# Patch embedding, per-token head attention and four experts on one core: attention and experts put in one block, the first row loads, the second tile's weight loads and two weight splits moved

**Trace summary.** How to read it: one execution, slowest core, us unless ns; L and a number is a source line. 1 busy time by engine, 2 the same in 40 slices (tenths; PEclk the granted TensorE clock), 3 DMA queues, 4 the chain that set the end, 5 groups by cost and what they waited for, 6 DMA issues and landing times. The chain is left out here.

```text
span 1293.5 us, 22968 instructions
## 1 busy us (share of the span) xinstructions
PE 1194.3 (92%) x7336; PEld 1075.4 (83%) x7336; DVE 921.2 (71%) x1346; ACT 529.3 (41%) x1614; POOL 872.8 (67%) x849
## 2 busy tenths in 40 slices
PE   5879999999999999999999987159999999999996
PEld 4668888888888888888888876159999999999995
DVE  2699999999999999999999995134444444444441
ACT  0434445444544454444544442123433343334331
POOL 1166789889898998988889898524444445444542
PEclk9989999999999999999999998669999999999998
DMA  9584020220211202112020000448777777777770
GB/s 293 213 142 165 1 96 24 92 99 14 99 47 68 99 13 99 59 56 99 14 101 14 13 16 14 159 160 264 228 258 250 262 241 256 251 256 245 253 255 11
DMA packets 71998, 171.36 MB, mean 132 GB/s; under 512 B 23727, under 2 KB 45468, under 8 KB 67314
## 3 DMA queue, kind: packets, MB, share of 16 engines
q1 hardware_dynamic: 62034, 150.85, 35.9%
q0 software_dynamic: 9888, 19.54, 4.4%
HBM read 142.42 MB, written 31.68 MB: 135 GB/s over the span
## 5 line engine op out<-in xcount | busy, mean ns | idle before, releaser
L739 POOL TENSOR_TENSOR at_av_prod<-at_weight,at_qv 128x1536 f32<-128x1536 f32 x196 | 438.8, 2259 | 64.2 <-PE at_p_yT L481 63.0
L568 DVE TENSOR_TENSOR at_qk_prod<-at_qv,at_p_k 128x2304 f32<-128x2304 f32 x98 | 250.0, 2551 | 25.6 <-ACT at_qv L540 20.1
L604 DVE TENSOR_REDUCE at_score<-at_qk_prod 128x288 f32<-128x2304 f32 x98 | 249.3, 2544 | 0.1
L926 POOL DMA_INDIRECT out<-experts_y_out,experts_token x108 | 109.6, 1015 | 182.4 <-DVE experts_y_out L973 180.3
L992 ACT ACTIVATE experts_hT<-experts_p_he,w 128x384 f32<-128x384 f32 x216 | 125.7, 582 | 230.8 <-PE experts_p_he L1018 225.0
L426 PE MATMUL at_p_h<-WT,x_sb 128*128 128x196 f32 x1176 | 217.1, 335 | 2.9 <-ACT at_unread L521 2.2
L1031 PE MATMUL experts_p_oe<-w,experts_hT 128*128 128x192 f32 x1296 | 216.6, 326 | 0.0
L481 PE MATMUL at_p_yT<-ident,at_av_prod 128*128 128x128 f32 x1764 | 212.1, 275 | 3.4 <-POOL at_av_prod L739 3.4
L1031 PEld LDWEIGHTS experts_p_oe<-w,experts_hT 128*128 128x128 f32 x1296 | 209.8, 190 | 0.0
L481 PEld LDWEIGHTS at_p_yT<-ident,at_av_prod 128*128 128x128 f32 x1764 | 201.7, 142 | 6.0 <-POOL at_av_prod L739 3.8
L1018 PE MATMUL experts_p_he<-experts_xn_part,w_part 128*128 128x384 f32 x1080 | 200.3, 343 | 1.8 <-DVE experts_xn_part L961 1.8
(11 more groups left out here) (126 smaller groups left out, 1428.5 us busy)
## 6 DMA issues: line engine op xcount, KB each, us to landing
w_part<-w_part SPq DMA_DIRECT2D x36, 1536.0 KB, 6.6
x_sb<-xT SPq DMA_DIRECT2D x84, 448.0 KB, 6.2
w<-w_rows SPq DMA_DIRECT2D x36, 675.0 KB, 3.9
experts_x_in<-rows SPq DMA_DIRECT2D x36, 288.0 KB, 3.3
experts_x_in<-rows SPq DMA_DIRECT2D x36, 103.5 KB, 3.0
w_part<-at_w_high SPq DMA_DIRECT2D x4, 768.0 KB, 4.9
w_part<-w SPq DMA_DIRECT2D x4, 768.0 KB, 6.8
w_rows<-w SPq DMA_DIRECT2D x4, 576.0 KB, 13.8
```

What stands on the lines that cost most here:

```text
L568: nc.vector.tensor_tensor(qk_prod[:].rearrange("p (h k f) -> p h k f", h=HEADS, k=HEADS), q.broadcast_to([128, HEADS, HEADS, DV]), k.broad ...
L604: nc.vector.reduce_sum(score[t.parity][:, t.two * HEADS:(t.two + 1) * HEADS] .rearrange("p h k s -> p (h k s)"), qk_prod[:].rearrange("p ( ...
L739: last = nc.gpsimd.tensor_tensor(piece.rearrange("p (k h d) -> p k h d", k=HEADS, h=h1 - h0), w[:, :, h0:h1].broadcast_to(shape), v.unsque ...
L926: nc.gpsimd.indirect_dma_start(out, bass.IndirectOffsetOnAxis(ap=token[u][:, i:i + 1], axis=0), y_out[u][:, i, :], None, bounds_check=N - ...
```

**Starting point.**

| what (us from the span's start) | value |
|---|---|
| w1 split of expert 2 on VectorE (turn 6), two instructions | 0.95 from 55.81, 1.76 from 56.80 |
| w1 split of expert 3 on VectorE (turn 7), two instructions | 2.20 from 65.65, 3.00 from 67.88 |
| TensorE's wait for VectorE in turn 7 | 6.52, until 73.40 |
| SyncE's issues of the w2 rows | 71.76 to 87.8 |
| loads of group 2's patches, issue to landing, median of six | 12.5 |
| TensorE's patch matmuls of turns 9, 10, 11, 12, 13, 14 start | 84.62, 92.12, 99.63, 107.13, 114.63, 122.13 |
| first load of expert weights issued, tile 0 and tile 1 | 831.51 and 833.23 |
| GpSimd past its waits for the scatters | 835.8 |
| first load of expert rows issued | 844.97 |

**Computes.**

```python
def reference(x, ...):                        # x: 64 images, 3 x 224 x 224, float32
    h = einsum("npd,hd->nph", patchify(x), W) + b       # 64 * 196 = 12544 tokens, 768 -> 192
    a = layernorm(h) @ W_attn.T                          # q, k, v; 12 heads, two 8-wide halves
    # q, k, v are (image, token, head, 16): the softmax runs over the 12 heads of one token
    o = softmax(q1 k1 / sqrt(8)) v - lam * softmax(q2 k2 / sqrt(8)) v
    h = h + ((1 - LAMBDA_INIT) * o) @ W_out.T
    n = layernorm(h)
    e = argmax(softmax(n @ gate_w + gate_b - center))    # one of 4 experts for each token
    return h + gelu(n @ w1[e] + b1[e]) @ w2[e] + b2[e]   # 192 -> 768 -> 192
```

**Modification.**

`attend` and `experts` are put in one block, so that the barrier between them is gone. GpSimd no longer waits for the scatters; SyncE does, just ahead of its first row loads. Of the expert weights only tile 0's are loaded before those rows; tile 1's are loaded behind the rows of tiles 0 and 1. The w1 splits of experts 2 and 3 on VectorE move from turns 6 and 7 to turns 10 and 11. The order of SyncE's list is otherwise as it was. Shown without the lines that only change their indent:

```diff
-def attend(nc, sem, c, a, dram):
+def attend(nc, block, sem, c, a, dram):
...
-    SPLIT_IN = {4: (0, 1), 6: (2,), 7: (3,)}
+    SPLIT_IN = {4: (0, 1), 10: (2,), 11: (3,)}
...
-        with nc.Block() as block:
             @block.sync
             def _(sp):
...
                 for e in range(E):
                     sp.wait_ge(w_low, e + 1)
                     sp.dma_start(dram["w1_part"][e, :, 0], w1_high[e % 2][:]).then_inc(w_stored, 16)
...
                 for e in range(E):
                     row = dram["w2"][e]
...
                 for g in range(2, GROUPS):
                     sp.wait_ge(patch_done, (g - 1) * GT)
                     load_patches(sp, c, a, g % 2, g * GTOK)
...
                 sp.wait_ge(w2_stored, 48 * E)
-                for j in range(2):
-                    expert = expert_of(sp, c, j)
-                    load_part(sp, c, dram, j, expert)
-                    load_w2(sp, c, dram, j, expert)
+                expert = expert_of(sp, c, 0)
+                load_part(sp, c, dram, 0, expert)
+                load_w2(sp, c, dram, 0, expert)
                 sp.wait_ge(padded, 16 * (SPARE + E))
...
                 loop(pool, step)
-                for u in range(STEPS):
-                    pool.wait_ge(scattered[u], 16 * (GROUPS // 2))
+        return scattered
...
-def experts(nc, sem, c, a, dram, out, passed):
+def experts(nc, block, sem, c, a, dram, out, passed, scattered):
...
-        with nc.Block() as block:
             @block.sync
             def _(sp):
...
+                for done in scattered:
+                    sp.wait_ge(done, 16 * (GROUPS // 2))
                 for j in range(2):
                     load_rows(j, first_row_of(sp, c, j))
+                expert = expert_of(sp, c, 1)
+                load_part(sp, c, dram, 1, expert)
+                load_w2(sp, c, dram, 1, expert)
                 with sp.Fori(0, TILES // 2 - 1) as i:
...
-        for phase in (lambda sem: prepare(nc, sem, c, a, passed), lambda sem: attend(nc, sem, c, a, dram),
-                      lambda sem: experts(nc, sem, c, a, dram, out, passed)):
-            with ExitStack() as stack:
-                phase(in_phase(stack))
+        with ExitStack() as stack:
+            prepare(nc, in_phase(stack), c, a, passed)
+        with ExitStack() as stack:
+            with nc.Block() as block:
+                scattered = attend(nc, block, in_phase(stack), c, a, dram)
+                experts(nc, block, in_phase(stack), c, a, dram, out, passed, scattered)
```

More of the change, by code:

```diff
@@ new lines, in _, with step @@
+        @block.tensor
+        def _(pe):
+            def step(i, u):
+                t = At(i, u, PATCH_AT)
+                if t.there:
+                    if t.slot == 0:
+                        pe.wait_ge(x_loaded[t.half], t.i * (16 * KI) + 16 * KI)
+                    wait(pe, mean_done, t.tile)
+                    for k in range(KI):
+                        nc.tensor.matmul(p_h[:, 0:DG], x_sb[t.half][:, k, t.slot * 128:(t.slot + 1) * 128],
+                                         c["WT"][:, k, :], start=k == 0, stop=False)
+                    mm = nc.tensor.matmul(p_h[:, 0:DG], c["one_row"][:], c["bias"][:], start=False, stop=True)
+                    mm.then_inc(patch_done, 1)
+                t = At(i, u, NORM_AT)
+                if t.there:
+                    pe.wait_ge(xn_done, t.tile + 1)
+                    wait(pe, xt_copied, t.tile)
+                    for k in range(ND):
+                        mm = nc.tensor.transpose(p_xT[:, k, 0:128], xn[t.two][:, k * KD:(k + 1) * KD], c["ident"][:])
+                    mm.then_inc(xt_done, 1)
+                t = At(i, u, OUT_AT)
+                if t.there:
+                    pe.wait_ge(yt_copied, t.tile + 1)
+                    wait(pe, h1_done, t.tile)
+                    for k in range(2):
+                        mm = nc.tensor.matmul(p_o[:, 0:DG], yT[:, k, :], c["WoT"][:, k, :],
+                                              start=k == 0, stop=k == 1)
+                    mm.then_inc(out_done, 1)
+                t = At(i, u, PLACE_AT)
+                if t.there and t.last:
+                    pe.wait_ge(chosen_done, t.group + 1)
+                    wait(pe, base_done, t.group)
+                    flat = chosen_b[:].rearrange("p j e -> p (j e)")
+                    for j in range(GT):
+                        nc.tensor.matmul(p_rank[:, j * E:GT * E], (c["ones_b"] if j else c["before"])[:],
+                                         flat[:, 0:(GT - j) * E], start=j == 0, stop=j == GT - 1,
+                                         skip_group_check=True)
+                    for j in range(GT):
+                        mm = nc.tensor.matmul(p_rank[:, GT * E:(GT + 1) * E], c["ones_b"][:], chosen_b[:, j, :],
+                                              start=j == 0, stop=j == GT - 1, skip_group_check=True)
+                    mm.then_inc(rank_done, 1)
+                t = At(i, u, QKV_AT)
+                if t.there:
+                    pe.wait_ge(xt_copied, t.tile + 1)
+                    wait(pe, qkv_copied, t.tile)
+                    for k in range(ND):
+                        nc.tensor.matmul(p_qv[:, 0:2 * D].rearrange("p (x f) -> p x f", x=2), xT[:, k, :],
+                                         c["WqkvT"][:, k, :].rearrange("p (x f) -> p x f", x=3)[:, 0:3:2, :],
+                                         start=k == 0, stop=k == ND - 1)
+                    wait(pe, qk_done, t.tile)
+                    for k in range(ND):
+                        mm = nc.tensor.matmul(p_k[:, 0:D], xT[:, k, :], c["WqkvT"][:, k, D:2 * D],
+                                              start=k == 0, stop=k == ND - 1)
+                    mm.then_inc(qkv_done, 1)
+                t = At(i, u, SUM_AT)
+                if t.there:
+                    pe.wait_ge(av_done, t.tile + 1)
+                    wait(pe, yt_copied, t.tile)
+                    for k, pieces in ((0, HEADS), (1, HEADS // 2)):
+                        for n in range(pieces):
+                            at = (k * HEADS + n) * 128
+                            mm = nc.tensor.matmul(p_yT[:, k, 0:128], av_prod[t.two][:, at:at + 128],
+                                                  c["ident"][:], is_transpose=True,
+                                                  start=n == 0, stop=n == pieces - 1)
+                    mm.then_inc(yt_done, 1)
+            loop(pe, step)
@@ new lines, in _, with step @@
+        @block.scalar
+        def _(act):
+            def step(i, u):
+                t = At(i, u, PROB_AT)
+                if t.there and not t.two:
+                    act.wait_ge(less_done, t.pair + 1)
+                    nc.scalar.activation(score[t.parity][:], score[t.parity][:], ACT.Exp, scale=SCALE)\
+                        .then_inc(exp_done, 1)
+                t = At(i, u, NORM_AT)
+                if t.there:
+                    act.wait_ge(shift_done, t.pair + 1)
+                    wait(act, xt_done, t.tile - 1)
+                    nc.scalar.activation(xn[t.two][:], h0_sb[t.u][:, 0:D], ACT.Identity, bias=shift[:, t.one],
+                                         scale=rstd[:, t.one]).then_inc(xn_done, 1)
+                t = At(i, u, NORM_AT)
+                if t.there:
+                    act.wait_ge(xt_done, t.tile + 1)
+                    wait(act, qkv_done, t.tile)
+                    nc.scalar.copy(xT[:], p_xT[:, :, 0:128]).then_inc(xt_copied, 1)
+                t = At(i, u, H1_AT)
+                if t.there:
+                    row = rows[t.half][:, t.slot, 0:D]
+                    act.wait_ge(h1_done, t.tile + 1)
+                    wait(act, squares_h_done, t.tile)
+                    nc.scalar.activation(unread[0][:], row, ACT.Copy, scale=-1.0 / D, accum_out=neg_mean_h[:])\
+                        .then_inc(mean_h_done, 1)
+                t = At(i, u, PATCH_AT)
+                if t.there:
+                    act.wait_ge(patch_done, t.tile + 1)
+                    wait(act, h1_done, t.tile - STEPS + 1)
+                    wait(act, xn_done, t.tile - STEPS + 1)
+                    nc.scalar.copy(h0_sb[t.u][:], p_h[:, 0:DG]).then_inc(h0_done, 1)
+                    nc.scalar.activation(unread[1][:], p_h[:, 0:D], ACT.Copy, scale=-1.0 / D,
+                                         accum_out=neg_mean[:, t.one]).then_inc(mean_done, 1)
+                t = At(i, u, H1_AT)
+                if t.there:
+                    if t.slot == 0:
+                        wait(act, eps_h_done, t.group - 1)
+                    act.wait_ge(mean_h_done, t.tile + 1)
+                    nc.scalar.activation(unread[2][:], row, ACT.Square, bias=neg_mean_h[:],
+                                         accum_out=squares_h[t.half][:, t.slot:t.slot + 1]).then_inc(squares_h_done, 1)
+                t = At(i, u, PATCH_AT)
+                if t.there:
+                    act.wait_ge(h0_done, t.tile + 1)
+                    act.wait_ge(mean_done, t.tile + 1)
```

(233 more changed lines are left out.)

679 lines of the change are left out of this document (171 added, 508 removed).

**Outcome.** The kernel now needs 0.73% more time.

The changed kernel took 1305.27 us (median of 9 runs, 1299.01 to 1307.81); its ratio to the kernel before is 1.0073, 95% interval [1.0053, 1.0092]: about 9.4 us slower. (The two medians are 11.2 us apart; the gains and losses told for whole kernels go by the ratio.) The profiled executions differ by 10.0 us in span, 1303.5 against 1293.5 us.

What follows compares the result with a forecast made beforehand. TensorE was taken to set the pace once the pipeline is full, with SyncE's row loads as the chain between attention and experts. Sum: 1294.1 - 7.7 + 10.4 + 3.5 = 1300.3 us; predicted 1300.0, range 1294.0 to 1305.0.

Steps and rivals of the forecast that it cites:

- the end of the last split: VectorE, turn 11: product from 99.12, less 7.9 us, plus two splits of 2.7 to 5.2 us each, ends at 97 to 102.
- the landing of the patches: Group 2's patches land 33 us after the last split, at 130 to 135, say 132.5; turn 14 starts 10.4 us later.
- The slack: Before turn 14 in the old kernel: patches landed at about 104 us, needed at 122.13, leaving 18 us.
- The clock: TensorE after idling over 10 us at turn 14: near half clock as after turn 7's idle, adding 3.5 us.
- Nothing is given back: Attention's full pipeline: TensorE sets the pace, one turn in 7.5 us, so its wait is not recovered.
- VectorE's saving in turns 6 and 7: Early attention turns: the 8 us VectorE gains there are lost in the wait for group 2's patches.
- The border: Attention to experts: no GpSimd drain (8.07 us), rows behind one tile's weights; statistics at 841.7 instead of 849.34, 7.7 us gained.
- The way to the other side: Splits 2.7 us each, w2 stores drain 8 us sooner, turn 14 within 1 us: about 1287 us; faster by over 0.2%: 0.12.

**Why the prediction was right, and where it missed.**

**The main cause.** The kernel is 9.4 us slower (ratio 1.0073) because the patches of group 2, which TensorE needs from turn 14 on, stand behind the stores of the w1 splits in SyncE's ordered list, and VectorE now makes the last two splits in turns 10 and 11 instead of 6 and 7. With the last split at 94.6 instead of 70.9 us those patches let TensorE go only at 129.88, after an idle time of 12.57 us and 7.75 us later than turn 14 had started before. With the patches issued ahead of the late splits, and all else as changed, the wait was gone and the kernel ran at 0.9943 of the time before instead of 1.0073. With the splits' move as the only change it ran at 1.0103.

**Where the splits end, and when the patches land.** The prediction put the end of the last split at 97 to 102 us and the landing of the patches 33 us later, 130 to 135. The split ended at 94.6: both moved splits took 2.7 us (0.95 + 1.76), and this execution was 2.1 us ahead from its second turn on, mostly because the twelve patch matmuls of turn 1 took 2.26 us instead of 3.69, which no edit touches. The 33 us were read from the DMA engines going quiet at about 104 us, but in the kernel before the last of those patches landed only at 106.2, 35.3 us after the store that follows the last split. In the changed kernel it took 35.2 us from that store to the start of turn 14. So an early split and a landing read too short nearly cancelled: 129.88, at the edge of the forecast, is partly luck. The slack was 15.9 us and not 18; the store came 23.7 us later, and the difference, 7.8 us, is what turn 14 was late (7.75, against 10.4 forecast; without the head start of 2.1 us it would be 9.9).

The 5.2 us that the split in turn 7 took (2.20 + 3.00) did not come back in turn 11. In turn 7 a product of GpSimd (5.17 us from 64.09) ran beside it, and the split took 5.2 us in all four traces that have it there; in turn 11 GpSimd was idle until 94.03, and it took 2.7 us in all three traces. The Trainium skill, GPSIMD Engine Reference, section Specifications, states that GpSimd's SBUF interfaces are shared with VectorE, with contention for VectorE instructions in a 2-port mode or with two SBUF inputs. The split's second instruction has two SBUF inputs, and its 3.00 against 1.76 us agree; whether the first one (2.20 against 0.95) runs in a 2-port mode no run shows. In turn 10 it was GpSimd that paid: the split's second instruction had started first (82.75, the product 83.33) and kept its 1.76 us, and the product took 5.49 us where it takes 4.46 otherwise.

**The clock.** 3.5 us were added for TensorE at half clock after its wait, by the likeness of turn 7. In the trace of the changed kernel it was 4.5 us, the growth of the lateness from turn 14 (+7.75) to turn 15 (+12.23), with the granted clock at 0.50 to 0.61 from 124 to 140. In the trace of the kernel with the splits' move as its only change it was 1.9 us, with the clock back at about 133 us. So the loss is there both times, but its size changes from execution to execution, and what sets it is open; 3.5 lies between the two.

**Nothing is given back.** TensorE paces the full pipeline at 7.5 us a turn: the 12.2 us of turn 15 were still 12.2 at the last patches. The prediction's claim that VectorE's saving in turns 6 and 7 would be lost in the wait held too: turn 13 started 5 us early and turn 14 late.

**The border.** A gain of 7.7 us was forecast and 6.2 us measured (17.6 instead of 23.8 us from the slot table to the first statistics). The mechanism, a drain and a queue, was right; the size missed because the rows were issued 12.0 us after the table, not 11.2 (SyncE waited 3.7 us for the last padding rows, which landed 5.9 us after their issue), and took 5.6 us from there to their use, not the 5.0 that lie between the forecast issue at 836.7 and the forecast use at 841.7. The four ways to combine the two halves of the border take, from table to statistics: both as before 23.8 and 24.3 us (two kernels), only the weights moved 24.0, only the block end gone 23.1, both 17.6 to 18.0 (three kernels). So the two are one behind the other: the drain of 8.07 us holds the issue of the rows, the weights in the queue hold their landing, and neither pays alone. The Trainium skill, DMA: Bandwidth & Descriptors, section Queues, rings and completion order, states that on each DMA engine descriptors are consumed in ring order; rows behind two tiles' weights, used 11.5 us after their issue (841.53 to 853.00) and behind one tile's 5.6 us (851.23 to 856.83), agree.

**What the sum left out.** Two terms. The first is 1.5 us in the last turns of the attention (12.18 us late at the last patches, 13.68 at the slot table). It is again the clock: after a pause that both kernels have, three steps of TensorE took 6.96 us instead of 5.39, with the granted clock at 0.62 from 788 to 792 us where the kernel before had 1.00. Why it stayed low longer is open: from the last patches to the table it took 69.8 us here and 69.9 in the kernel with the patches ahead of the late splits, but 68.3 to 68.4 us in the five others, the one with the late splits alone among them. The second is 1.6 us in the experts, where GpSimd paused 5.2 us before a scatter and TensorE then waited 1.4 us. The pause is in all four traces of kernels with one block, at the same tile, and in none of the three with two. It comes with the merged block; what it is, is open.

**The steps that missed.** The mechanism and the direction were right at the late patches and at the border; sizes were off. Against the forecast, turn 14 came 2.6 us less late, the clock cost 1.0 us more, the border gave 1.5 us less, the two terms outside the sum cost 3.1 us, and some 0.9 us lie in small steps of the experts. That is 10.0 us between the traces where 6.2 were forecast. By the ratio the kernel came at 1.0073 x 1294.1 = 1303.5 us, inside the 1294 to 1305 forecast; the median of its own runs, 1305.27, lies just above it.

**The way to the other side** needed the w2 stores to drain some 8 us sooner. They did not: the DMA engines' share stayed above 1 from 96 to 120 us, and from the last split's store to the patches it took 35.2 us, as in the kernel before (35.3).

**What to carry to other kernels.**

In an engine's ordered list a wait delays all that stands behind it: before a producer is moved, follow the whole list to the next thing that the bottleneck needs. Read when a load arrives from its own landing, not from the DMA engines' share. Here 16 us of slack, not 18, met 24 us of delay, and moving the six loads ahead turned a loss of 9.4 us into a gain of 7.4. Two waits that stand one behind the other pay only when both are cut; measure the four corners before crediting either.

**What was not expected of the hardware.**

GpSimd's drain at the block's end took 8067 ns to the digit in the kernel before, in that with the splits moved alone and in that with only the weights moved, though GpSimd was past its waits for the scatters; the drain at the end of the first block, before any scatter, took 414 ns. With that drain gone, GpSimd paused 5.2 us before the same scatter of the experts in every such kernel. The same bitwise instruction of the split took 0.95 us with GpSimd idle and 2.20 us beside a product of GpSimd. After nearly the same wait of TensorE (12.57 and 11.74 us) the half clock cost 4.5 us in one trace and 1.9 us in another. From trace to trace the first turns moved by up to 3.5 us (turn 1's bias matmul at 30.3 to 33.8 us), and the kernel before spread over 1292.17 to 1302.09 us on one chip, while seven of its nine runs beside the changed kernel took 1293.87 to 1294.21.
